# The second layer's B product on four row quarters of the array, in four banks, with a wait at each change of banks

### Which function is being tuned?

```python
# x: (32, 32, 512); 32 slots, rank 16
base_out = jnp.einsum('bti,oi->bto', x, W) + b
A = lora_As[adapter_mapping]                  # (32, 512, 16)
Bm = lora_Bs[adapter_mapping]                 # (32, 16, 512)
lora_h = jnp.einsum('bti,bir->btr', x, A)
lora_out = jnp.einsum('btr,bro->bto', lora_h, Bm)
return base_out + lora_out * SCALING          # SCALING = 2
...
gate = jnp.einsum('bsh,mh->bsm', x, W_gate)   # of what the lines above return
up = jnp.einsum('bsh,mh->bsm', x, W_up)
h = jax.nn.silu(gate) * up
out = jnp.einsum('bsm,hm->bsh', h, W_down)
```

### What was edited?

B runs on four row quarters (32 rows, two sequences, 64 tokens) rather than two row halves. In each of four steps `i`, four matmuls of four row quarters add to four different banks; in the next step each quarter goes to the next bank. Before each step but the first there is a wait for all four banks' matmuls of the step before. `ad_m` holds only the 64 columns of each quarter; so the mask is one VectorE instruction over 128 rows rather than four over 32, and GpSimd no longer clears `ad_m`. A's product writes all four quarters at the same columns. `QR` is 32, `QT` 64, `HR` 64, `HT` 128.

```diff
-HALVES = ((1, 0), (3, 2), (0, 1), (2, 3))
...
-        ad_m = sb("ad_m", [P, 2 * HT], F32)
+        ad_m = sb("ad_m", [P, 2 * QT], F32)
...
-            pool.memset(ad_m[:, :], 0.0).then_inc(s["low_cleared"], 1)
...
-                dve.wait_ge(s["low_cleared"], 1)
-                low = bank[KT * n + 3][:, 0:2 * HT].rearrange("p (g t) -> p g t", g=2)
-                masked = ad_m[:, :].rearrange("p (g t) -> p g t", g=2)
-                for j in range(4):
-                    rows, tok = slice(j * QR, (j + 1) * QR), j % 2 * QT
-                    mask = con[rows, C_BM:C_BM + QT].unsqueeze(1).to_broadcast([QR, 2, QT])
-                    dve.tensor_tensor(masked[rows, :, tok:tok + QT], low[rows, :, tok:tok + QT], mask, ALU.mult
-                                      ).then_inc(s["ad_m_made"], 1)
+                mask = con[:, C_BM:C_BM + QT].unsqueeze(1).to_broadcast([P, 2, QT])
+                dve.tensor_tensor(ad_m[:, :].rearrange("p (g t) -> p g t", g=2),
+                                  bank[KT * n + 3][:, 0:2 * QT].rearrange("p (g t) -> p g t", g=2), mask, ALU.mult
+                                  ).then_inc(s["ad_m_made"], 1)
...
-                            rows, at = slice(j * QR, (j + 1) * QR), gg * HT + j % 2 * QT
+                            rows, at = slice(j * QR, (j + 1) * QR), gg * QT
...
-                        pe.wait_ge(s["ad_m_made"], 4 * (n + 1))
+                        pe.wait_ge(s["ad_m_made"], n + 1)
...
-                for i, places in enumerate(HALVES):
-                    if i >= 2:
-                        pe.wait_ge(s["half_added"], 4 * n + 2 * (i - 1))
+                for i in range(4):
+                    if i:
+                        pe.wait_ge(s["part_added"], 12 * n + 4 * i)
                     for gg in range(2):
                         g = 2 * n + gg
-                        for h in range(2):
-                            m, rows, tok = places[h], slice(h * HR, (h + 1) * HR), gg * TG + h * HT
-                            mm = pe.matmul(bank[KT * n + m][:, tok:tok + HT], bd[rows, g, m * P:(m + 1) * P],
-                                           ad_m[rows, gg * HT:(gg + 1) * HT], start=False, stop=(i >= 2 and gg == 1))
+                        for m in range(KT):
+                            j = (m - i) % 4
+                            rows, tok = slice(j * QR, (j + 1) * QR), gg * TG + j * QT
+                            mm = pe.matmul(bank[KT * n + m][:, tok:tok + QT], bd[rows, g, m * P:(m + 1) * P],
+                                           ad_m[rows, gg * QT:(gg + 1) * QT], start=False, stop=(i == 3 and gg == 1))
                             if gg == 1:
-                                mm.then_inc(s["c_done" if i >= 2 else "half_added"], 1)
+                                mm.then_inc(s["c_done" if i == 3 else "part_added"], 1)
```

More of the change, by code:

```diff
@@ L39 @@
 TG = GB * TB
-HB = GB // 2
-HR = HB * R1
-HT = HB * TB
 QB = GB // 4
@@ L191, in build_program @@
                  "ad_made", "wc_done", "wc_hi_made", "wc_lo_made", "x1_done",
-                 "x1_made", "x1_hi_made", "x1_lo_made", "low_done", "ad_m_made", "low_cleared", "half_added",
+                 "x1_made", "x1_hi_made", "x1_lo_made", "low_done", "ad_m_made", "part_added",
                  "c_done", "c_hi_made", "c_lo_made", "gu_w_made", "d_w_made", "gate_done", "up_done",
```

### What did one profiled run look like?

One profiled execution on the slowest core, in us unless ns is written; L12 is line 12 of the kernel. 1 busy time (PEld: TensorE's weight loads), 2 busy tenths in 40 slices (PEclk: granted clock), 3 DMA queues, 4 the chain that ended last, 5 costly groups with the idle time before them and its releaser, 6 DMA issues.

```text
span 239.3 us, 3495 instructions
## 1 busy us (share of the span) xinstructions
PE 235.0 (98%) x1170; PEld 187.8 (78%) x1170; DVE 106.3 (44%) x211; ACT 108.9 (46%) x211; POOL 19.1 (8%) x31
## 2 busy tenths in 40 slices
PE   8999999999999999999999999999999999999994
PEld 3476788887888888888888888888888888888883
DVE  4999896259132072233333222227333322222354
ACT  3787997374042174433443334443344433444230
POOL 2425457000000000000000000000000000000000
PEclk9999999999999999999999999999999999999999
DMA  5998239990000000000000000003100000000004
GB/s 159 292 304 254 63 69 384 396 309 0 3 0 3 0 0 0 0 0 0 0 0 0 0 0 0 3 0 132 46 0 0 0 0 0 0 0 0 3 0 175
DMA packets 10336, 15.52 MB, mean 65 GB/s; under 512 B 3732, under 2 KB 5652, under 8 KB 10324
## 3 DMA queue, kind: packets, MB, share of 16 engines
q1 hardware_dynamic: 9204, 13.67, 17.8%
q0 software_dynamic: 832, 1.57, 1.9%
q10 hardware_dynamic: 288, 0.12, 0.3%
HBM read 13.27 MB, written 2.10 MB: 64 GB/s over the span
## 4 chain that ended last, share of the span: by engine, by line
PE 95%; DVE 2%; issue 1%; DVEq 0%
PE bank L1050 21%; PE bank L1051 21%; PE bank L1085 10%; PE bank L1083 10%; PE bank L963 7%; PE bank L965 7%; PE bank L964 7%; PE bank L924 2%; PE bank L1035 2%; PE bank L980 1%; PE bank L876 1%; PE bank L1014 1%; PE bank L932 1%; PE bank L1059 1%; PE bank L1058 1%
## 5 line engine op out<-in xcount | busy, mean ns | idle before, releaser
L1050 PE MATMUL bank<-c_hi,gu_w 128*128 128x512 f32 x224 | 87.3, 390 | 0.0
L1051 PE MATMUL bank<-c_lo,gu_w 128*128 128x512 f32 x224 | 87.1, 389 | 0.0
L821 DVE TENSOR_TENSOR h<-gact,bank 128x512 f32<-128x512 f32 x27 | 18.6, 689 | 84.1 <-PE bank L1051 83.1
L1050 PEld LDWEIGHTS bank<-c_hi,gu_w 128*128 128x128 f32 x224 | 42.1, 188 | 8.8
L1051 PEld LDWEIGHTS bank<-c_lo,gu_w 128*128 128x128 f32 x224 | 42.1, 188 | 8.7
L1083 PE MATMUL bank<-h_hi,d_w 128*128 128x512 f32 x104 | 40.5, 389 | 0.0
L1085 PE MATMUL bank<-h_lo,d_w 128*128 128x512 f32 x104 | 40.5, 389 | 0.0
L489 ACT ACTIVATE h_hi<-h 128x512 fp32r<-128x512 f32 x27 | 17.1, 632 | 40.8 <-DVE h L821 40.8
L483 ACT ACTIVATE gact<-bank 128x512 f32<-128x512 f32 x27 | 16.2, 599 | 42.0 <-PE bank L1051 41.9
L825 DVE TENSOR_TENSOR h_lo<-h,h_hi 128x512 fp32r<-128x512 f32 x27 | 18.7, 693 | 9.8 <-ACT h_hi L489 9.8
L1083 PEld LDWEIGHTS bank<-h_hi,d_w 128*128 128x128 f32 x104 | 19.5, 188 | 4.1
(11 more groups left out here) (137 smaller groups left out, 252.6 us busy)
## 6 DMA issues: line engine op xcount, KB each, us to landing
x<-in_x SPq DMA_DIRECT2D x4, 512.0 KB, 12.1
out_t<-x SPq DMA_DIRECT2D x8, 256.0 KB, 2.1
wg_raw<-in_wg SPq DMA_DIRECT2D x1, 1792.0 KB, 7.3
wu_raw<-in_wu SPq DMA_DIRECT2D x1, 1792.0 KB, 14.0
wd_raw<-in_wd SPq DMA_DIRECT2D x1, 1792.0 KB, 19.9
w<-in_w SPq DMA_DIRECT2D x4, 256.0 KB, 4.2
w_raw<-in_w SPq DMA_DIRECT2D x1, 1024.0 KB, 15.9
q<-in_q SPq DMA_DIRECT2D x1, 512.0 KB, 5.9
```

What stands on the lines that cost most here:

```text
L821: dve.tensor_tensor(h[:, parity, :], gact[:, parity, :], bank[2 * parity + 1][:, :], ALU.mult).then_inc(s["h_made"], 1)
L1050: pe.matmul(bank[2 * parity + part][:, :], w, c_hi[:, k, tok], start=(k == 0), stop=False)
L1051: mm = pe.matmul(bank[2 * parity + part][:, :], w, c_lo[:, k, tok], start=False, stop=(k == KT - 1))
```

### How long did it take before?

| | |
|---|---|
| median of 3 runs | 241.36 us |
| the profiled execution | 240.97 us, span 239.3 us |
| TensorE, matmul busy | 235.0 us, 98% of the span |
| TensorE, weight load busy | 187.8 us, 78% |
| VectorE / ScalarE / GpSimd busy | 106.3 / 108.9 / 19.1 us |
| chain that ended last | PE 95%, DVE 2%, issue 1% |
| granted TensorE clock | full speed in all 40 slices |

### What did the forecast say?

The prediction took TensorE to bound the kernel: six new waits cost 2.7 us, faster streaming of B saves 1.9 us, so 0.8 us slower, 242.1 us, range 240.5 to 244.0.

### Did it help?

The edit cost 1.3% of the run time.

The changed kernel takes 244.18 us (median of 4 runs, 243.52 to 246.61; the fastest is the profiled one) beside 241.28 us for the kernel before, on the same chip: a ratio of 1.0131, 95% interval 1.0089 to 1.0174. The forecast was 242.1 us with a range of 240.5 to 244.0, which the median leaves by 0.2 us. It is slower, as forecast, but by 2.9 us and not by 0.8.

A forecast was written before the change was run, and what follows sets the result against it.

The forecast's parts named there:

- TensorE's own time sets the end: Whole kernel: TensorE, busy 98% of the span and 95% of the chain that ended last, is the bound.
- The waits: In B, three new waits a half for the step just issued: about 0.45 us each, six times 2.7 us.
- the saving as forecast: B streams in about 1.03 us a half rather than 1.99, saving 0.96 us a half, 1.9 us in two.
- four row quarters go as four column quarters do: B on row quarters takes A's pace, 16 ns an instruction, so about 1.03 us a half.
- four in flight where B has two: Reading of A's 16 ns an instruction against B's 62 ns: half the elements in a quarter of the time.
- The rival that weight loads pace B at 62 ns each, whatever their rows: B's 64 loads take 4.0 us a half; with the waits the kernel is near 247 us; chance 7%.
- The other side, that a wait's cost hides behind the next load: In B, the next step's weight load overlaps the drain: about 0.25 us a wait, 1.5 us in all, kernel 241.0 us.

### Why was the prediction wrong in size?

The direction was right, and so was the reading that TensorE's own time sets the end: of the 2.5 us between the two profiled executions 2.27 lie in B (1.99 to 3.12 us in the first half), and what follows B takes 155.8 us in both kernels. The waits carried the sign: at their measured price, and with the saving as forecast, 2.36 - 1.92 = 0.4 us would have been left.

**The main cause.** Three waits a half for the step just issued cost 0.39 us each, 2.4 us in the two halves, and the quarters give back 0.1 us of it. Two runs show it from both sides. The changed kernel with each row quarter kept on one bank, the same instructions without the waits (it leaves out part of the low-rank product), takes 1.94 us for B of a half and 241.02 us in all, beside 241.70 for the kernel before. The kernel before, with its two row halves and only the waits added, takes 3.06 us for B of a half and 243.28 us in all.

**The step that failed: "four row quarters go as four column quarters do".** The prediction took the pace of the A product, 16 ns an instruction on four column quarters, for B on four row quarters, and so a saving of 0.96 us a half. The saving was 0.05 us. The difference that counted is the weights: A's have 32 columns, B's have 128 before and after the change. Cutting rows and tokens in half left an instruction of B as it was on its tile: one every 110 ns on a half (55 ns with two in turn) and one every 110 ns on a quarter (27.5 ns with four). Twice the instructions on twice the tiles is the same time. Two runs on quarters without waits tell what paces them: with half the tokens B still takes 1.92 us; with 32 weight columns in place of 128 it takes 1.03 us, A's time. The shown weight loads go the same way: 186 to 188 ns for 128 columns, at 32, 64 and (in the base product) 128 rows alike, and 105 to 110 ns for 32 columns.

The Trainium skill, "TensorE: Matmul & The Clock Gate", section "LDWEIGHTS (loading the stationary operand)", has the weight load's time in ns go by the columns, divided by 1.2, and not by the rows; the estimate from it is 107 ns for 128 columns and 27 ns for 32. The trace agrees with the first, with 110 ns between a tile's instructions; with 32 columns a tile's instructions were 56 ns apart, so there the rule alone doesn't give the pace.

For the kernel before this is less settled. An instruction on a half brings 128 tokens, and the one with 64 tokens and 32 columns took 56 ns on its tile, half of 110: the tokens may have paced the halves as much as the columns did, and no run cuts either of them there. For the change it makes no difference, since the columns hold the quarters at 110 ns.

The rows before the change held a hint. B's load showed 188 ns and A's 110, though B's has half the rows: the columns were the difference. The prediction read A's quicker pace as "four in flight where B has two" with half the elements, and left out that A's loads are also shorter.

**The waits: right in kind, a little too dear.** The forecast was 0.45 us each; they cost 0.39 on the quarters and 0.36 on the halves. Six make 2.4 us (2.7 forecast). With the saving at its measured 0.05 us a half, 6 x 0.39 - 2 x 0.05 = 2.3 us, which is what B lost. That these two add up is no test, since both are taken against the same run without the waits; the run with two row halves and the waits alone, 0.36 us each, is the test. The interval of the whole kernel's difference, 2.1 to 4.2 us, holds 2.3. The forecast made its wait of the last matmul, 219 ns, and a load, 188 ns; the 219 were A's row, and a B row on a quarter showed 270. That the price is made of these two parts is not shown.

**The rival that weight loads pace B at 62 ns each, whatever their rows.** It was right that fewer rows don't make an instruction shorter on its tile, and wrong in the price: it took the loads one after another, 4.0 us for 64, and 247 us in all (with the prediction's own 0.45 us a wait its sum would be 248). The loads of different row tiles overlap, two abreast at 55 ns and four abreast at 27.5. The Trainium skill, "TensorEngine Tiling (Array Packing)", section "Key Properties", has tiles load and multiply in parallel; the trace agrees, with 64 loads of 187 ns in 1.94 us.

**The other side, that a wait's cost hides behind the next load,** didn't come: the loads of a step start only after the wait. In the changed kernel the 16 loads of a step stand in 0.54 us, and the next 16 start 0.30 us after them; in the kernel before with the waits added it is eight loads in 0.52 us and 0.28 us. A wait cost 0.36 to 0.39 us and not 0.25.

### What carries over to other kernels?

Here, splitting small matmuls over twice the tiles of the array saved 0.05 us of 1.99, because it left the time between two instructions on one tile at 110 ns. Before such a change, ask for the time between two instructions on the same tile (the time between starts, times the tiles in flight): if rows and elements shrink but the weight columns stay, and every matmul brings new weights, as B's do, that time may stay as well. A wait for the work just issued on the same engine cost 0.36 to 0.39 us here. The waits of the kernel before, which look one step back with the next step in flight, left no gap: its 32 weight loads of a half stand in one unbroken row of 1.86 us.

### What was not expected of the hardware?

The wait's price is not the idle time that the profile shows. TensorE's idle time at the six waits adds up to 1.0 us (0.17 us each), while they cost 2.4 us (0.39 us each). A likely account of the difference is the last matmul's row: it lasts 270 ns, of which all but 27 overlap with its successor in a stream and none do before a wait; 0.17 + 0.24 = 0.41 us. It is not shown: the ends of these rows are modelled, and on the two row halves with the waits added the same sum, 0.09 us of idle time and 272 - 55 ns, gives 0.31 us beside 0.36 measured.

In these small products a matmul's shown duration followed its weight columns and hardly its elements: 272 ns with 128 tokens, 270 with 64, 271 with 32, all with 128 columns, but 214 to 219 ns with 32 columns.
